# Two-layer graph attention on one core: TensorE's operands moved to multiples of 64 bytes

### What is the reference?

```python
u = jnp.einsum('bid,bjd->bij', h, h) / temper
a = jax.nn.softmax(u, axis=-1)
delta = a * adjacency_matrix
attn = delta / (jnp.sum(delta, axis=-1, keepdims=True) + 1e-10)
hl = h @ wl.T + b_l
hs = h @ ws.T + b_s
hr = h @ wr.T + b_r
ctx = einsum('bij,bjd->bid', attn * upper, hl) + diag_a[..., None] * hs + einsum('bij,bjd->bid', attn * lower, hr)
o = relu((ctx - mean) / jnp.sqrt(var + LN_EPS) * g + beta)
```

### What does the change do?

The tensors that TensorE reads as matmul operands are declared first, each with a size that is a multiple of 64 bytes. A row of `hw_hi` becomes 1,600 bytes instead of 1,544, of which 386 elements are still read. A row of `hw_lo` becomes 384 elements, 1,536 bytes, without the two columns of zeros; the matmul with `hw_lo` as moving operand therefore writes 384 columns instead of 386, and the memsets of the zeros are gone.

```diff
+    LINE = 64
+    HW_ROW = -(-EXT * 4 // LINE) * (LINE // 4)
...
-        ident = sb("ident", [P, P])
-        tri = sb("tri", [P, 2, P])
-        minus_half = sb("minus_half", [P, TILES])
         w_hi = sb("w_hi", [P, layers, KB, 3 * dim], F32R)
         w_lo = sb("w_lo", [P, layers, KB, 3 * dim], F32R)
+        ht_hi = sb("ht_hi", [P, 2, KB, n_rows], F32R)
+        ht_lo = sb("ht_lo", [P, 2, KB, n_rows], F32R)
+        et_hi = sb("et_hi", [P, TILES, n_rows], F32R)
+        et_lo = sb("et_lo", [P, TILES, n_rows], F32R)
+        hw_hi = sb("hw_hi", [P, TILES, 2, HW_ROW], F32R)
+        hw_lo = sb("hw_lo", [P, TILES, 2, dim], F32R)
+        dg = sb("dg", [P, 2, 2, 2, P], F32R)
...
         w_stage = sb("w_stage", [P, 3 * dim])
         bias = sb("bias", [P, layers, 3, dim])
         gamma = sb("gamma", [P, dim])
         beta = sb("beta", [P, dim])
+        ident = sb("ident", [P, P])
+        tri = sb("tri", [P, 2, P])
+        diag_junk = sb("diag_junk", [P, TILES, P])
+        hs = sb("hs", [P, TILES, EXT])
+        minus_half = sb("minus_half", [P, TILES])
         gamma_t = sb("gamma_t", [P, KB])
         beta_t = sb("beta_t", [P, KB])
...
-        hw_hi = sb("hw_hi", [P, TILES, 2, EXT], F32R)
-        hw_lo = sb("hw_lo", [P, TILES, 2, EXT], F32R)
...
                     pe.matmul(dst, a_hi, b_hi, start=first and m == 0, stop=False)
-                    pe.matmul(dst, a_hi, b_lo, start=False, stop=False)
+                    pe.matmul(dst[:, 0:b_lo.shape[1]], a_hi, b_lo, start=False, stop=False)
...
-                                        hw_hi[:, j, n, :], hw_lo[:, j, n, :])], first=m == 0, last=False)
+                                        hw_hi[:, j, n, 0:EXT], hw_lo[:, j, n, :])], first=m == 0, last=False)
...
-            for hw, one in ((hw_hi, 1.0), (hw_lo, 0.0)):
-                pool.memset(hw[:, :, :, dim:dim + 1].bitcast(F32), one).then_inc(consts, 1)
-                pool.memset(hw[:, :, :, dim + 1:EXT].bitcast(F32), 0.0).then_inc(consts, 1)
+            pool.memset(hw_hi[:, :, :, dim:dim + 1].bitcast(F32), 1.0).then_inc(consts, 1)
+            pool.memset(hw_hi[:, :, :, dim + 1:EXT].bitcast(F32), 0.0).then_inc(consts, 1)
```

More of the change, by code:

```diff
@@ L68, in sem @@
             return ctx.enter_context(nc.semaphore(name))
-        ident = sb("ident", [P, P])
-        tri = sb("tri", [P, 2, P])
-        minus_half = sb("minus_half", [P, TILES])
         w_hi = sb("w_hi", [P, layers, KB, 3 * dim], F32R)
         w_lo = sb("w_lo", [P, layers, KB, 3 * dim], F32R)
+        ht_hi = sb("ht_hi", [P, 2, KB, n_rows], F32R)
[5 more added lines that the diff above has]
+        dg = sb("dg", [P, 2, 2, 2, P], F32R)
+        e_sb = sb("e_sb", [P, TILES, n_rows])
+        adj_sb = [sb(f"adj_{g}", [P, TILES, n_rows]) for g in "ab"]
+        x_sb = [sb(f"x_{g}", [P, TILES, dim]) for g in "ab"]
+        x_norm = sb("x_norm", [P, TILES, dim])
+        z = sb("z", [P, TILES, dim])
+        proj = sb("proj", [P, 2, 2, dim])
+        u_off = sb("u_off", [P, 5 * P])
         w_stage = sb("w_stage", [P, 3 * dim])
@@ L278, in _ @@
                 pe.matmul(rot_ps[0][:, :], diag_junk[:, 0, :], flat(diag_junk, 0, n_rows), start=True, stop=True)
-            pe.wait_ge(consts, 10)
+            pe.wait_ge(consts, 8)
             pe.wait_ge(x_norm_dve_done, TILES - X_ACT)
@@ L359, in attend @@
                         products(dst, [(et_hi[:, j, lo:hi], et_lo[:, j, lo:hi],
-                                        hw_hi[:, j, n, :], hw_lo[:, j, n, :])], first=m == 0, last=False)
+                                        hw_hi[:, j, n, 0:EXT], hw_lo[:, j, n, :])], first=m == 0, last=False)
                     pe.wait_ge(dg_done, at(it, s, 2 * (i + 1), N_DG))
                     products(dst, [(dg[:, i % 2, 0, n, :], dg[:, i % 2, 1, n, :],
-                                    hw_hi[:, i, n, :], hw_lo[:, i, n, :])
+                                    hw_hi[:, i, n, 0:EXT], hw_lo[:, i, n, :])
                                    for n in range(2)], first=False).then_inc(c_ready, 1)
@@ L875, in proj_low @@
                         pool.wait_ge(hw_hi_done, at(it, s, 2 * t + (n + 1), EIGHT))
-                        pool.tensor_tensor(hw_lo[:, t, n, 0:dim], proj[:, t % 2, n, :],
+                        pool.tensor_tensor(hw_lo[:, t, n, :], proj[:, t % 2, n, :],
                                            hw_hi[:, t, n, 0:dim].bitcast(F32), ALU.subtract).then_inc(hw_lo_done, 1)
```

### Where does the old version spend its time?

How to read it: one execution, slowest core, us unless ns; L and a number is a source line. 1 busy time by engine, 2 the same in 40 slices (tenths; PEclk the granted TensorE clock), 3 DMA queues, 4 the chain that set the end, 5 groups by cost and what they waited for, 6 DMA issues and landing times.

```text
span 1221.7 us, 18789 instructions
## 1 busy us (share of the span) xinstructions
PE 1204.9 (99%) x7146; PEld 1184.1 (97%) x7146; DVE 914.9 (75%) x2046; ACT 514.8 (42%) x1061; POOL 537.9 (44%) x614
## 2 busy tenths in 40 slices
PE   9999999999999999999999999999999999999996
PEld 7899999999999999999999999999999999999995
DVE  6567994679955898558985599755997568966688
ACT  4345433355333453344443434435343453435441
POOL 4364343454524444334444254442454434444334
PEclk9999999999999999999999999999999999999998
DMA  8001320013200131001310023100221003210000
GB/s 301 20 21 40 107 78 1 1 61 96 69 2 1 61 113 53 1 1 61 112 53 1 1 68 106 53 1 1 90 84 53 1 3 110 71 42 1 1 27 27
DMA packets 37002, 60.85 MB, mean 50 GB/s; under 512 B 2352, under 2 KB 27952, under 8 KB 36912
## 3 DMA queue, kind: packets, MB, share of 16 engines
q1 hardware_dynamic: 36624, 59.26, 14.9%
q10 hardware_dynamic: 288, 0.39, 0.1%
HBM read 47.06 MB, written 12.58 MB: 49 GB/s over the span
## 4 chain that ended last, share of the span: by engine, by line
PE 96%; DVE 2%; issue 1%; POOL 0%; ACT 0%; DMA 0%; POOLq 0%; DVEq 0%
PE rot_ps L271 16%; PE rot_ps L272 16%; PE rot_ps L273 16%; PE u_ps L271 14%; PE u_ps L272 14%; PE u_ps L273 14%; PE rot_ps L337 3%; PE u_ps L329 1%; PE rot_ps L346 1%; DVE et_lo L619 0%; ACT x_norm L416 0%; DVE x_stats L556 0%; DMA x_norm<-x_dram 0%; POOL rstd L893 0%; DVE z L684 0%
## 5 line engine op out<-in xcount | busy, mean ns | idle before, releaser
L876 POOL TENSOR_TENSOR hw_lo<-proj,hw_hi 128x384 fp32r<-128x384 f32 x256 | 260.9, 1036 | 332.9 <-ACT hw_hi L468 332.9
L271 PE MATMUL rot_ps<-w_hi,ht_hi 128*128 128x384 f32 x1152 | 392.5, 341 | 0.8 <-DVE proj L647 0.8
L272 PE MATMUL rot_ps<-w_lo,ht_hi 128*128 128x384 f32 x1152 | 388.3, 337 | 0.0
L273 PE MATMUL rot_ps<-w_hi,ht_lo 128*128 128x384 f32 x1152 | 388.0, 337 | 0.0
L271 PEld LDWEIGHTS rot_ps<-w_hi,ht_hi 128*128 128x128 f32 x1152 | 216.4, 188 | 1.1 <-DVE proj L647 1.1
L272 PEld LDWEIGHTS rot_ps<-w_lo,ht_hi 128*128 128x128 f32 x1152 | 216.5, 188 | 0.0
L273 PEld LDWEIGHTS rot_ps<-w_hi,ht_lo 128*128 128x128 f32 x1152 | 216.2, 188 | 0.0
L441 ACT ACTIVATE u_off<-u_ps 128x384 f32<-128x384 f32 x64 | 28.0, 438 | 364.2 <-PE u_ps L273 364.2
L647 DVE TENSOR_TENSOR proj<-rot_ps,bias 128x384 f32<-128x384 f32 x256 | 138.3, 550 | 52.5 <-PE rot_ps L273 52.4
L888 POOL TENSOR_TENSOR dg<-et_hi,tri 128x256 fp32r<-128x256 f32 x128 | 103.5, 809 | 140.9 <-PE u_ps L273 140.9
L468 ACT ACTIVATE hw_hi<-proj 128x384 fp32r<-128x384 f32 x256 | 125.8, 519 | 82.5 <-DVE proj L647 82.4
(11 more groups left out here) (88 smaller groups left out, 2047.1 us busy)
## 6 DMA issues: line engine op xcount, KB each, us to landing
out_dram<-z SPq DMA_DIRECT2D x64, 192.0 KB, 1.9
x_norm<-x_dram SPq DMA_DIRECT2D x15, 768.0 KB, 4.5
adj_a<-adj_t_dram SPq DMA_DIRECT2D x8, 1024.0 KB, 5.4
adj_b<-adj_t_dram SPq DMA_DIRECT2D x8, 1024.0 KB, 5.5
x_a<-x_dram SPq DMA_DIRECT2D x8, 768.0 KB, 4.6
x_b<-x_dram SPq DMA_DIRECT2D x8, 768.0 KB, 4.9
w_stage<-w_t_dram SPq DMA_DIRECT2D x4, 576.0 KB, 5.3
e_sb<-w_t_dram SPq DMA_DIRECT2D x1, 576.0 KB, 4.9
```

Source lines behind the costliest of these rows:

```text
L271: pe.matmul(dst, a_hi, b_hi, start=first and m == 0, stop=False)
L272: pe.matmul(dst, a_hi, b_lo, start=False, stop=False)
L273: done = pe.matmul(dst, a_lo, b_hi, start=False, stop=last and m == n - 1)
L876: pool.tensor_tensor(hw_lo[:, t, n, 0:dim], proj[:, t % 2, n, :], hw_hi[:, t, n, 0:dim].bitcast(F32), ALU.subtract).then_inc(hw_lo_done, 1)
```

### How long did it take before?

| what | value |
|---|---|
| time, median of 3 (lowest to highest) | 1225.69 us (1224.52 to 1226.82) |
| profiled execution: its time, its span | 1223.43 us, 1221.7 us |
| TensorE matmuls busy | 1204.9 us (99%), 7,146 instructions |
| VectorE, GpSimd, ScalarE busy | 914.9 (75%), 537.9 (44%), 514.8 us (42%) |
| mean granted TensorE clock | 0.996 |

### Did it help?

The kernel needs nearly the same time, 0.38% less.

The changed kernel takes 1220.53 us (median of six runs, 1220.22 to 1221.38) against 1225.21 us before (1224.45 to 1226.82): 4.7 us less, ratio 0.9962 (0.9949 to 0.9975). It is faster by 0.4%, which is clear of the scatter between runs and about an eighth of the 35.5 us that were forecast.

The account below looks back on a forecast made before the run. TensorE was taken to set the time, with 96% of the chain, through the distance between matmul starts. From 1225.7 us, 35.0 for alignment and 0.5 for dropped columns came off: 1190 us, range 1150 to 1227.

Parts of the forecast that it names:

- reads go in pieces of 64 bytes: TensorE's operand reads: a sweep starting off a multiple of 64 touches one piece more, 6.7 ns; aligning saves 35.0 us.
- The extra piece of the stationary operand: TensorE's weights: if their extra piece is exposed too, up to 44 us more come off.
- the gap's 13 to 17 ns: Time added to each TensorE matmul beyond its columns at 2.4 GHz, hardly depending on width.
- the chance of a third that it kept for no change: Chance that the time stays the same, given as 0.34, since no row compares two alignments.
- Its account of the addresses: Before, tensors lie end to end behind 1,552 bytes, so every operand starts off a multiple of 64.
- The whole gap: The added 13 to 17 ns over 6,528 TensorE matmuls, about 95 us, part of it perhaps from start addresses.
- The rival: TensorE's added 13 to 17 ns are a fixed weight-change cost, blind to addresses; time stays at 1225 us; chance 0.34.
- The 0.5 us for the two columns dropped: Low-part matmuls, 384 and 256 of them, each without two columns: 0.5 us saved for certain.

### Why was the prediction wrong?

**The main cause of the gain is the distance between the weights and the transposed activations, not alignment.** The two are the moving and the stationary operand of the projections, and the projections' starts fill 596 of the 1,222 us of the span before. The change happened to bring that distance from 576 bytes past a multiple of 2,048 bytes to a multiple of it. A pad of 1,472 bytes behind the weights, put into the kernel before with nothing else of the change, gave that distance and took the time from 1224.8 to 1219.4 us (ratio 0.9957, 0.9941 to 0.9974), more than the change's 4.7 us. In the changed kernel, 576 bytes of padding between the two brought the time back from 1220.5 to 1223.1 us though every operand still started on a multiple of 64. With the weights alone or the activations alone moved by 32 bytes in the changed kernel, the 18 projections behind the scores went from 173.8 to 174.5 ns; with both moved together they stayed at 173.8. Why the distance acts is not shown.

**The step that failed** is that reads go in pieces of 64 bytes, so that a sweep that starts off a multiple costs one piece more, 6.7 ns. That term stood for 35.0 us (projections, scores and the context's low parts) and measured nothing: with every operand of the changed kernel moved to 32 bytes past a multiple of 64, the kernel took 1220.58 us against 1220.53, and none of the three groups got slower; with the projections' and scores' operands of the kernel before moved onto multiples of 64, 1224.04 us, ratio 0.9992 (0.9983 to 1.0001). The extra piece of the stationary operand, which might have brought 44 us more, was not there either: with the activations alone off by 32 the kernel took 1219.54 us. The size had fitted because the gap's 13 to 17 ns lie near two pieces (13.3 ns), and a number that fits is no cause. That 1220.5 us lies between the forecast 1150 and 1227 is luck: the range was open up to no change, and the gain came from a term that the sum didn't have. The prediction itself said that no row compared two alignments; the chance of a third that it kept for no change was too little against that. Its account of the addresses was off as well: the softmax and diagonal parts already started on multiples of 64, so not every operand was misaligned. The whole gap was given as about 95 us; from the distances given there it is 104, but nothing was worked out from it.

**The rival was nearly right.** This, the forecast's strongest case for no change, held that the 13 to 17 ns that each matmul takes beyond its columns are a fixed cost, blind to the start address. In the best stretches, before as in other layouts, the starts of 384 columns lie 173.3 ns apart (173.4 in the changed kernel) at a granted clock of 1.00, 13.3 ns above the 160 of the columns at 2.4 GHz, and no layout of the ten tried got the mean below 173.6. That this floor comes from changing the weights, as the rival had it, was not tested. What neither side had was that a part of the gap above that floor, up to 4 ns in some stretches, goes with where the two operands lie to each other. Over the whole trace the mean fell from 175.1 to 173.8 ns; times 3,400 matmuls that is 4.4 us.

For the gap itself, the Trainium skill's page "TensorE: Matmul & The Clock Gate", section "Wait — 56ns, not 53.3ns?", gives 2.5 ns beyond the columns for back-to-back matmuls at the full clock. This case's fp32r matmuls, each with new weights, don't agree: 13.3 ns at best.

**The 0.5 us for the two columns dropped**, called certain, are in their own matmuls but not in the time. With the new rows and columns of the projections' parts alone in the kernel before, the 640 matmuls with a low part went from 176.9 to 175.9 ns (0.6 us), but the high part's from 176.6 to 177.1, and the context's sum stayed at 333.4 us; the kernel took 1225.42 us, ratio 1.0005 (0.9995 to 1.0014). With them the score matmuls of 512 columns lost 2.9 ns each (228.2 to 231.0 in the mean of the trace), which is 0.8 us. The changed kernel has the same loss (231.6 ns, 1.0 us); with the pad alone these matmuls stayed at 228.2.

**What stays open.** Why the distance counts, with what period, and which remainders are good: 0 and 32 were, 576 and 640 weren't, and 128 bytes is not the period. Nor does the distance fix a price for each matmul: in the kernel before, 90 projections with the same weights took 15.99 us in one step and 15.69 in the next, and with the old remainder back in the changed kernel only some stretches turned slow. Two such paces show at 576 alone; at 0 and 32 the stretches of 90 run at 173.3 to 173.7 ns, at 640 at 175.6 to 176.0, but for the first of each trace, which waits for other engines. It isn't chance, for in the kernel before each step of a pair keeps nearly the same pace from pair to pair. Nor is it the DMA traffic: in the kernel before the slow stretch had the DMA engines busy for 0.20 of the time and the fast one for 0.00, but with the new rows of the parts alone the first step of the last pair ran fast (173.4 ns) at 0.16 and the next slow (176.7) at 0.00, where the six pairs before it had it the other way round. It looks like a state that a stretch enters behind the scores or the transposes and then keeps; what sets it there wasn't tried. In the pads all tensors behind the activations moved with them, so what the distances from the weights to those do was not told apart.

### What carries over to other kernels?

Where matmuls follow one another without idle time, look at the distance from start to start within each stretch, not at the mean of a group: two paces for the same instruction (177.7 and 174.3 ns here) say that something other than its own work sets it. Before crediting a new layout to alignment, shift the whole of it by half a line (32 bytes here: 1220.58 us for 1220.53); if the time stays, alignment is out. Then try the place of one operand to the other: here one pad gave the gain without the rest.

### What did the runs show that was not expected?

- The 18 projections behind the scores keep to the distance from the weights to the activations (modulo 2,048) in all 32 steps of ten kernels with different orders and alignments: 173.7 to 173.9 ns each at 0, 174.4 to 174.6 at 32, 176.9 to 177.4 at 576 and 175.8 to 176.0 at 640.
- The rows move other engines too: the mean of GpSimd's `hw_lo` is 1,036 ns in the four kernels with the old rows and 1,112 to 1,114 in the six with the new ones, and VectorE's `et_lo` went from 947 to 995. TensorE waited 0.5 us for `et_lo` in the whole run after, and not for `hw_lo`. After:

```profile
L878 POOL TENSOR_TENSOR hw_lo<-proj,hw_hi 128x384 fp32r<-128x384 f32 x256 | 280.8, 1113 | 323.5 <-ACT hw_hi L471 323.5
L622 DVE TENSOR_TENSOR et_lo<-e_sb,et_hi 128x512 fp32r<-128x512 f32 x128 | 127.3, 995 | 2.5 <-ACT et_hi L475 2.5
```
